# Attention with its projections, scores and values spread over five lags, and the context's transposes and values worked out in the linear stage

## What was changed

In both attention stages the pipeline goes from three lags to five. The scores of a tile are now written one step after its keys and queries, and the product with the values follows one step later, the output projection another step later. On TensorE the order within a step is now: output projection, keys, scores, queries, values (windowed attention only), product with the values, input transposes, transposes of that product, transposed maximum and scores, transposes of the attention output, less the maximum. For this q_t, k_t and the values are double buffered, the maximum's transpose moves to bank p_kv and the attention output's to bank p_in. VectorE and ScalarE are reordered to match, and each lag adds one step at the ends of the pipeline.

In the linear stage the context tile is loaded too, TensorE transposes it beside the normalised x, ScalarE copies it, TensorE projects it to values between the transposes of q and k and the k, v projection, and ScalarE copies these and stores both (128 KB and 256 KB a tile) to two new tensors in DRAM, which cross attention loads again. Cross attention no longer transposes the context or projects values. The first load of x in cross attention is split in one tile and three.

The parts for ScalarE and TensorE in the linear stage, the first loads and the order on TensorE in attention:

```diff
                 if st.has(1):
-                    n = st.n(1)
+                    n, s = st.n(1), st.slot(1)
                     act.wait_ge(xt_ready, n + 1)
                     after(act, kv_ready, n - 1)
-                    nc.scalar.copy(xn_t[:, st.slot(1), :], p_xt[:, 0:D]).then_inc(xt_copied, 1)
+                    nc.scalar.copy(xn_t[:, s, :], p_xt[:, 0:D])
+                    after(act, kept[s], 32 * st.use(1))
+                    nc.scalar.copy(ctx_t[:, s, 0, :], p_xt[:, D:D + P])
+                    nc.scalar.copy(ctx_t[0:C - P, s, 1, :], p_xt[0:C - P, D + P:2 * D]).then_inc(xt_copied, 1)
+                    if not isinstance(st.pair, int) or n + 2 <= N:
+                        act.dma_start(token[:, s, :], k.ctx_tok[bass.ds(n + 2, 1)].rearrange("a s c -> (a s) c")
+                                      ).then_inc(token_loaded[s], 16)
                 if st.has(2):
 
                     n, s = st.n(2), st.slot(2)
@@ -414,8 +436,22 @@
                     nc.scalar.copy(qk_t[0:QK, 0, :], p_qkt[0:QK, 0:P])
                     nc.scalar.activation(qk_t[0:QK, 1, :], p_qkt[0:QK, P:2 * P], ACT.Identity, bias=k.col("kb", rows=QK),
                                          scale=k.col("kg", rows=QK)).then_inc(qkt_copied, 1)
+                if st.has(1):
+                    n, s = st.n(1), st.slot(1)
+                    act.wait_ge(values_ready, n + 1)
+                    nc.scalar.copy(values[:, s, :, 0:HD], p_xt[:, 0:D].rearrange("p (h c) -> p h c", c=HD)).then_inc(
+                        values_copied, 1)
+                    act.wait_ge(values_copied, n + 1)
+                    act.nop(nofuse=True)
+                    act.dma_start(k.ctx_t_dram[bass.ds(n, 1)].rearrange("a p c d -> (a p) c d"), ctx_t[:, s]).then_inc(
+                        kept[s], 16)
+                    act.dma_start(k.values_dram[bass.ds(n, 1)].rearrange("a p h c -> (a p) h c"), values[:, s]
+                                  ).then_inc(kept[s], 16)
 
...
                     n, s = st.n(1), st.slot(1)
                     pe.wait_ge(xn_ready, n + 1)
-                    after(pe, xt_copied, n)
+                    pe.wait_ge(token_loaded[s], 16 * (st.use(1) + 1))
+                    after(pe, values_copied, n)
                     for c in range(KD):
-                        t = nc.tensor.transpose(p_xt[:, c * P:(c + 1) * P], xn[:, s, c * P:(c + 1) * P],
-                                                k.const("ident"))
-                    t.then_inc(xt_ready, 1)
+                        nc.tensor.transpose(p_xt[:, c * P:(c + 1) * P], xn[:, s, c * P:(c + 1) * P],
+                                            k.const("ident"))
+                    nc.tensor.transpose(p_xt[:, D:D + P], token[:, s, 0:P], k.const("ident"))
+                    nc.tensor.transpose(p_xt[0:C - P, D + P:2 * D], token[:, s, P:C], k.const("ident")).then_inc(
+                        xt_ready, 1)
                 if st.has(4):
                     n, s = st.n(4), st.slot(4)
                     pe.wait_ge(gram_masked, n + 1)
@@ -559,6 +598,14 @@
                     t.then_inc(qkt_ready, 1)
                 if st.has(1):
                     n, s = st.n(1), st.slot(1)
+                    if st.starts(1):
+                        pe.wait_ge(xv_loaded, 32)
+                    for i, rows in enumerate((P, C - P)):
+                        t = nc.tensor.matmul(p_xt[:, 0:D], ctx_t[0:rows, s, i, :], k.wa[0:rows, 2, i, :], start=i == 0,
+                                             stop=i == KD - 1)
+                    t.then_inc(values_ready, 1)
...
+                for a, b, loaded in ((0, 1, x_head), (1, 4, x_second), (4, 8, x_loaded), (8, 12, x_loaded),
+                                     (12, 16, x_loaded)):
+                    sp.dma_start(k.x[:, a:b, :], k.x1_dram.rearrange("(s n) d -> s n d", n=N)[:, a:b, :]
+                                 ).then_inc(loaded, 16)
+                    if a == 1:
                         for slot in range(2):
-                            sp.dma_start(token[:, slot, :], k.ctx_tok[slot]).then_inc(token_loaded[slot], 16)
+                            sp.dma_start(ctx_t[:, slot], k.ctx_t_dram[slot]).then_inc(ctx_loaded[slot], 16)
...
+                if st.has(5):
+                    n = st.n(5)
+                    pe.wait_ge(att_t_copied, n + 1)
+                    o = p_pv[:, 0:D]
+                    for i in range(KD):
+                        t = nc.tensor.matmul(o, att_t[:, i, :], wo[:, i, :], start=i == 0, stop=i == KD - 1)
+                    t.then_inc(o_ready, 1)
                 if st.has(2):
-                    n = st.n(2)
-                    pe.wait_ge(in_copied, n + 1)
-                    after(pe, v_copied, n)
+                    n, s = st.n(2), st.slot(2)
+                    if cross:
+                        pe.wait_ge(ctx_loaded[s], 16 * (st.use(2) + 1))
+                    else:
+                        pe.wait_ge(in_copied, n + 1)
+                        after(pe, v_copied, n)
+                    after(pe, k_copied, n)
+                    after(pe, m_copied, n - 1)
                     for c in range(KD):
-                        t = project(p_q[:, c * P:(c + 1) * P], c * P, wq, [(0, P), (1, P)])
-                    t.then_inc(q_ready, 1)
-                    for c in range(KD):
-                        t = project(p_kv[:, D + c * P:D + (c + 1) * P], c * P, wk, kv_chunks)
+                        o = p_kv[:, D + c * P:D + (c + 1) * P]
+                        for i in range(KD):
+                            rows = C - P if cross and i else P
+                            key_in = ctx_t[0:rows, s, i, :] if cross else in_t[:, i, :]
+                            t = nc.tensor.matmul(o, wk[0:rows, i, c * P:(c + 1) * P], key_in, start=i == 0,
+                                                 stop=i == KD - 1)
                     t.then_inc(k_ready, 1)
...
                 if st.has(3):
...
+                    n, s = st.n(3), st.slot(3)
                     after(pe, exp_ready, STRIPS * n)
                     pe.wait_ge(q_copied, n + 1)
...
-                if st.has(3):
-                    n = st.n(3)
+                if st.has(2):
+                    n = st.n(2)
+                    pe.wait_ge(in_copied, n + 1)
+                    after(pe, q_copied, n)
+                    for c in range(KD):
+                        for i in range(KD):
+                            t = nc.tensor.matmul(p_q[:, c * P:(c + 1) * P], wq[:, i, c * P:(c + 1) * P], in_t[:, i, :],
+                                                 start=i == 0, stop=i == KD - 1)
+                    t.then_inc(q_ready, 1)
+                    if not cross:
+                        pe.wait_ge(k_copied, n + 1)
+                        for i in range(KD):
+                            t = nc.tensor.matmul(p_kv[:, 0:D], in_t[:, i, :], wv[:, i, :], start=i == 0,
+                                                 stop=i == KD - 1)
+                        t.then_inc(v_ready, 1)
+                if st.has(4):
+                    n, s = st.n(4), st.slot(4)
+                    if cross:
+                        pe.wait_ge(values_loaded[s], 16 * (st.use(4) + 1))
+                    else:
+                        pe.wait_ge(v_copied, n + 1)
+                    after(pe, x_ready, n)
+                    for i in range(STRIPS):
+                        hold(pe, exp_ready, STRIPS * n + i + 1)
+                        for j in range(4):
+                            h = 8 * (j // 2) + 2 * i + j % 2
+                            at = 32 * (h % 4)
+                            t = nc.tensor.matmul(p_pv[at:at + 32, h // 4 * P:(h // 4 + 1) * P],
+                                                 v1[:, s, h, :], prob[:, i, j * P:(j + 1) * P],
+                                                 start=True, stop=True)
+                    t.then_inc(pv_ready, 1)
+                if st.has(1):
+                    n, s = st.n(1), st.slot(1)
+                    pe.wait_ge(xn_ready, n + 1)
+                    after(pe, in_copied, n)
+                    if st.has(5):
+                        pe.wait_ge(att_t_copied, st.n(5) + 1)
+                    for c in range(KD):
+                        t = nc.tensor.transpose(p_in[:, c * P:(c + 1) * P], xn[:, s, c * P:(c + 1) * P],
+                                                k.const("ident"))
+                    t.then_inc(in_ready, 1)
+                if st.has(4):
+                    n = st.n(4)
                     pe.wait_ge(pvt_copied, n + 1)
                     for c in range(4):
                         t = nc.tensor.transpose(p_pv[:, c * P:(c + 1) * P], pv_t[:, c * P:(c + 1) * P],
                                                 k.const("ident"))
                     t.then_inc(turned_back, 1)
...
                 if st.has(3):
                     n = st.n(3)
...
                     pe.wait_ge(max_ready, STRIPS * (n + 1))
```

(83 more changed lines are left out.)

153 lines of the change are left out of this document (66 added, 87 removed).

## What the kernel has to compute

```
x = x + _L0_attn_ref(_layernorm(x, axis=-1), ...)            # linear attention
x = x + _L0_xattn_ref(_layernorm(x, axis=-1), ctx_768, ...)  # cross attention
x = x + _L0_ffn_ref(_layernorm(x, axis=-1), ...)
x = x + _L1_attn_ref(_layernorm(x, axis=-1), ...)            # windowed attention

def _L0_xattn_ref(x, context, Wq, bq, Wk, bk, Wv, bv, Wo, bo):   # 16 heads of 16 channels
    q = split_heads(x @ Wq + bq)
    k = split_heads(context @ Wk + bk)
    v = split_heads(context @ Wv + bv)
    scores = jnp.einsum('bhqd,bhkd->bhqk', q, k) * scale
    attn = jax.nn.softmax(scores, axis=-1)
    out = jnp.einsum('bhqk,bhkd->bhqd', attn, v)
    return out.transpose(0, 2, 1, 3).reshape(B, S, D_EMBED) @ Wo + bo
```

## Where the time went without the edit

| what | value |
|---|---|
| time, median of three runs | 1030.05 us (1028.65 to 1032.26) |
| the profiled execution: its own time | 1027.1 us |
| the profiled execution: its span | 1025.4 us |
| TensorE busy / VectorE busy / ScalarE busy, share of the span | 85% / 54% / 38% |
| linear stage, one step (from L371 at 107.17 to L371 at 114.79) | 7.62 us |
| linear stage, 100 to 150 us: VectorE busy / TensorE busy | 46.09 us / 36.15 us |
| cross attention, one step (from L900 at 224.24 to L900 at 234.65) | 10.41 us |
| cross attention, 200 to 250 us: TensorE busy / VectorE busy | 49.88 us / 28.27 us |
| windowed attention, one step (from L900 at 684.16 to L900 at 695.72) | 11.56 us |

### One profiled run, no edit

How to read it: one execution, slowest core, us unless ns; L and a number is a source line. 1 busy time by engine, 2 the same in 40 slices (tenths; PEclk the granted TensorE clock), 3 DMA queues, 4 the chain that set the end, 5 groups by cost and what they waited for, 6 DMA issues and landing times. The chain is left out here.

```text
span 1025.4 us, 22889 instructions
## 1 busy us (share of the span) xinstructions
PE 871.5 (85%) x7649; PEld 649.9 (63%) x7650; DVE 556.6 (54%) x1409; ACT 393.2 (38%) x1108; POOL 287.2 (28%) x454
## 2 busy tenths in 40 slices
PE   4888856999999734999999499999995599999985
PEld 2444424777777633999999367777773366666663
DVE  3999973555555532343433255545541467777753
ACT  1444431445444410212121033434332367776752
POOL 1666641111110342000000222111202454444321
PEclk9999975999999756999999799999998899999986
DMA  5796003000000011111112400000000000000000
GB/s 173 269 377 206 15 21 103 10 14 8 12 8 2 1 42 62 37 36 36 36 36 67 144 17 12 17 10 10 5 1 16 5 13 9 19 20 18 14 12 31
DMA packets 37873, 49.78 MB, mean 49 GB/s; under 512 B 4852, under 2 KB 32404, under 8 KB 37688
## 3 DMA queue, kind: packets, MB, share of 16 engines
q1 hardware_dynamic: 34312, 40.07, 11.8%
q0 software_dynamic: 2640, 7.21, 2.1%
q10 hardware_dynamic: 864, 1.76, 0.5%
HBM read 36.68 MB, written 12.33 MB: 48 GB/s over the span
## 5 line engine op out<-in xcount | busy, mean ns | idle before, releaser
L782 DVE TENSOR_REDUCE a_smax<-a_p_s 128x4 f32<-128x512 f32 x128 | 82.0, 683 | 53.5 <-PE a_p_s L900 53.5
L790 DVE TENSOR_SCALAR a_q_t<-a_p_q,constants,a_q_bias 128x128 f32<-128x128 f32 x128 | 43.8, 405 | 99.8 <-PE a_p_q L854 99.8
L715 ACT ACTIVATE a_prob<-a_p_s 128x512 f32<-128x512 f32 x128 | 66.1, 602 | 68.6 <-PE a_p_s L961 68.6
L1290 PEld LDWEIGHTS e_p_h<-e_xs_t,e_w_now 128*128 128x128 f32 x736 | 87.3, 195 | 2.0 <-issue 0.9
L1290 PE MATMUL e_p_h<-e_xs_t,e_w_now 128*128 128x128 f32 x736 | 87.5, 278 | 0.5 <-issue 0.5
L1276 PE MATMUL e_p_y<-w,e_hidden_t 128*128 x368 | 83.2, 379 | 0.0
L170 POOL TENSOR_SCALAR a_rstd<-a_mv 128x1 f32<-128x1 f32 x32 | 6.1, 189 | 250.9 <-DVE a_mv L805 250.9
L1276 PEld LDWEIGHTS e_p_y<-w,e_hidden_t 128*128 128x128 f32 x368 | 68.1, 190 | 8.6
L1212 ACT ACTIVATE e_hidden_t<-e_p_h,e_b_now 128x128 f32<-128x128 f32 x92 | 26.3, 369 | 112.1 <-PE e_p_h L1290 112.1
L1228 DVE TENSOR_SCALAR e_hidden_t<-e_p_h,e_b_now 128x128 f32<-128x128 f32 x92 | 25.9, 344 | 73.7 <-PE e_p_h L1290 73.7
L525 PE MATMUL l_p_q<-l_wq,l_xn_t 128*128 128x512 f32 x128 | 61.4, 603 | 0.0
(11 more groups left out here) (263 smaller groups left out, 2010.3 us busy)
## 6 DMA issues: line engine op xcount, KB each, us to landing
w<-in_w_w SPq DMA_DIRECT2D x16, 1024.0 KB, 13.0
tokens_by_expert<-l_zero SPq DMA_DIRECT2D x23, 128.0 KB, 3.3
e_xs<-tokens_by_expert SPq DMA_DIRECT2D x23, 128.0 KB, 2.0
experts_output<-e_y POOLq DMA_DIRECT2D x23, 128.0 KB, 2.0
x<-in_x_seq SPq DMA_DIRECT2D x4, 512.0 KB, 5.2
x_by_sequence<-x SPq DMA_DIRECT2D x16, 128.0 KB, 1.7
x<-x_by_sequence SPq DMA_DIRECT2D x4, 512.0 KB, 6.3
out<-p_result SPq DMA_DIRECT2D x16, 128.0 KB, 1.7
```

What stands on the lines that cost most here:

```text
L715: nc.scalar.activation(prob[:, i, :], p_s[i][:], ACT.Exp).then_inc(exp_ready, 1)
L782: nc.vector.tensor_reduce(smax[:, i, 0:4], halves(p_s[i][:]), AX.X, ALU.max).then_inc(max_ready, 1)
L790: t = nc.vector.tensor_scalar(q_t[:, half, parity], p_q[:, half * P:(half + 1) * P], k.const("parity")[:, parity:parity + 1], q_bias[:, ha ...
L1290: t = nc.tensor.matmul(o, w1_now[:, s, i, j * P:(j + 1) * P], xs_t[:, i, :], start=i == 0, stop=i == KD - 1)
```

## A guess before measuring

Each of the three stages was taken as bound by a ring of waits through its step. The terms -17 + 1 + 5 + 13 = +2 gave about 1032 us, with 8 times in 10 between 1018 and 1044 us.

## Timing with the edit

New time over old: 1.0215, so slower.

The changed kernel takes 1051.06 us (median of four runs, 1050.33 to 1052.06), the kernel before 1029.35 us (four runs, 1025.07 to 1032.26). The ratio is 1.0215, with a 95% interval of 1.0177 to 1.0253. The profiled execution took 1051.39 us and its span is 1049.7 us, 24.3 us above the span of before.

What follows compares the result with a forecast made beforehand.

Steps and rivals of the forecast that it cites:

- cross attention gains 16: Cross attention: step falls from 10.41 to 9.3 us, saving 17 us over 16 steps, less 1 us for two more end steps.
- the linear stage loses 13: Linear stage: added transposes, copies and value projection make gram's result later, 0.9 us a step, 13 us over 15 steps.
- windowed attention loses 5: Windowed attention: step goes from 11.56 to about 11.8 us, which with the ends of the pipeline costs 5 us.
- the copies ahead of the q projection: Linear stage: the change adds 0.5 us of copies ahead of the q projection, delaying gram's result.
- its waits (0.9 us a step): Windowed attention: waits of the old order, 0.9 us a step, which the change trades for new ones.
- the new one of 0.6: Both attention stages: TensorE stands about 0.6 us for the copy of the product, covered only by the input transposes.
- the scores waiting on four exponentials: Windowed attention: scores wait on four exponentials, 2.07 us, behind an output and a key projection of about 1.7 us.
- the terms given for it: Cross attention's 10.41 us step: minus value projection 1.2, context's transposes 0.3, covered waits 0.3; plus new wait about 0.6.

## Afterwards

### Why the prediction was wrong

The forecast was 1032 us, within 1018 to 1044, with about even chances of faster and slower; the kernel took 1051.06, 2.15% more than before. The forecast had three terms: cross attention gains 16, the linear stage loses 13, windowed attention loses 5.

**The main cause.** The change adds two losses that each outweigh its one gain of 13.9 us. The linear stage became 19.7 us longer and windowed attention 16.3 us. With windowed attention put back in its old order alone the kernel took 1034.63 us instead of 1051.06. With the value projection of the linear stage and its copy left out alone it took 1035.04 us. Against the kernel before, measured beside them, these are ratios of 1.0036 and 1.002, where the whole change has 1.0215. (The two differences add to more than the loss, as cross attention's gain stands against them.)

**The linear stage: right mechanism, term too small.** It was said that VectorE is busy almost all the time and that the value projection, put between the transposes of q and k and the k and v projection, delays gram's mask; 0.9 us a step and 13 us were forecast. VectorE's wait for gram went from 0.1 to 1.0 us a step and the step from 7.90 to 8.92 us, which makes 15.5 us over the stage. Without these matmuls the step is 7.90 us again, though the context's transposes, copies and stores remain; with them moved behind the q projection it is 8.35 us. Some 0.3 us of the 1.16 us that these four matmuls take are changes of shape, as two of them have weights of 64 rows (in one shape they would take 4 x 0.22). The forecast also charged the copies ahead of the q projection; without the value projection they cost nothing, and the added DRAM traffic does not either, as the step is 8.9 us both at a DMA share of 1.07 (50 to 100 us) and at 0.24 (100 to 150 us). What was left out is the start: the first softmax product came 4.2 us later. 1.9 us of these are there already at the first statistics (12.14 us instead of 10.27), which wait for the first load of x. The loads of value weights and context are now issued beside it; whether they hold it up was not tried. The rest was not taken apart.

**Windowed attention: this step of the prediction failed.** It was said that the stage "only trades its waits (0.9 us a step) for the new one of 0.6 and for the scores waiting on four exponentials", 0.5, so that its step would be about 11.8 us. It is 12.56, with 11.50 before. The wait for the exponentials was right (0.44 us). Three things were not:

- The waits that go cost 0.52 us and not 0.9. The idle times of the weight loads there sum to 1.0 us, but the matmuls ahead still run in them; by the starts of the matmuls, 0.11 us were lost ahead of the transposes of the attention output, 0.41 ahead of the output projection, and none ahead of the maximum's transpose.
- The wait for the copy of the product costs 0.84 us and not 0.6 (0.91 in the row of the weight loads). ScalarE copies the next tile's values first, and that copy waits for this very product: the buffer has two slots, and with lags 2 and 4 the slot to be written is the one that the product of the same step reads. With the two copies exchanged the row shows 0.58 us and the step is 12.23.
- Changes of shape of the weights were not counted at all. The new order puts the two 128-row transposes of the attention output between two groups of 32-row matmuls, which before followed each other. TensorE's weight loads sit idle for 0.33 us ahead of the transposes and 0.17 us behind them, though all semaphores had come long before (the attention output was ready at 694.62, its transposes began at 695.84). With those transposes left out the step is 0.58 us shorter. They are 0.22 of it themselves, so the two changes cost 0.36 us. The page "TensorEngine Tiling (Array Packing)" of the Trainium skill has this in Key Properties: "Changing tiling mode (not just tile) drains the TensorE". By that rule the order of groups sets a price, and the traces agree: 0.09 us more between the matmuls on either side of such a change, none between two groups of 32 rows.

That makes 0.84 + 0.44 + 0.36 - 0.52 = 1.1 us a step, of which 0.2 was forecast and 1.06 measured. The 0.33 us of the copies' order and the 0.36 of the changes are shown by a run each; the other terms are read from the two traces alone. Over 13 full steps it is 13.9 us; the two further lags cost the remaining 2.4: the first product came 6.8 us later after the stage's start, and the last steps were 4.4 us shorter.

**Cross attention: mostly right.** A step of 9.3 us was forecast (the terms given for it make 9.2), and 16 us for the stage; it is 9.79 us and 13.9. The wait for the copy of the product is there with 0.58 us as forecast. Of the 0.5 us between, 0.36 are the same two changes of shape: with the two transposes left out the step is 9.20 us, 0.58 less, of which they are 0.22 themselves. The rest of it was not taken apart.

**The rest** is a clock: the stretch of routing and experts became 1.7 us longer with the same 1292 matmuls, at a mean granted clock of 0.85 instead of 0.86.

### What to carry to other kernels

Before work is moved into a stage to fill idle time of an engine, look at whether the place lies between two waits of the engine that is full: here the same four instructions of TensorE cost 1.02 us a step behind one wait, and 0.45 ahead of it. When TensorE's order is rearranged, keep groups of weights of the same shape together and count some 0.2 us for each change (0.36 us for two here). Read what a wait costs TensorE from the starts of its matmuls, as the idle time of a weight load includes matmuls that still run. Two slots cover a difference of one lag; at a difference of two the writer waits for the reader of the same step, and stands ahead of whatever its engine has to do next.

### What the runs showed of the hardware

A change of the weights' shape delayed the next matmul by about 0.09 us, whatever streamed ahead of it. At a granted clock of 1.00 the starts of two matmuls in a row are 0.11 us apart within one shape where the first streams 128 columns, and 0.22 us where it streams 256, or 512 in bf16. Between 128 rows and 32 rows or 32 columns, and from 64 rows to 128, they are 0.20 and 0.31 us apart. In most groups the second matmul behind such a change, or the second four of 32 rows, then comes another 0.06 to 0.10 us late. Between weights of 128 and of 64 columns there is no delay: the value projection of the linear stage starts 0.11 us behind the transposes of q and k.

The weight loads show the change larger than it is. Within one shape the next weights are loaded while the matmuls ahead stream; at a change the load begins right with its own matmul (695.839 and 695.841 us for the transposes of the attention output). So the idle time goes with the matmuls ahead: 0.12 to 0.20 us where these stream 128 columns, 0.33 where they stream 256, and 0.42 behind the mask's 512 columns in bf16. The profile calls it a wait for "issue", or puts it down to an engine that had long been done, and under 0.17 us the listings of this case don't show it in brackets at all.

The last stage had another clock in kernels that differ only ahead of it. With the same 1184 matmuls the last stage took 244.1 and 244.6 us at a mean granted clock of 0.92 (old windowed order; kernel before), 245.1 at 0.91 (changed kernel; projection moved), 247.0 at 0.90 (transposes out), 249.3 and 249.7 at 0.89 (product copied first; projection out). That is up to 5 us, or 0.5% of the kernel, from where the low stretches of the clock fall; why they fall otherwise in each kernel was not tried, and the order does not follow when the stage starts. So the steps of a stage are the safer measure of an edit of this size, and the total can hide it.
